# GpSimd takes the tokens' low part, the half sum and the residual of the scan stage from VectorE, and ScalarE rounds the tokens at step 13

### What is the reference?

```python
def step(h, inp):
    dt_t, B_t, C_t, x_t = inp
    dA = jnp.exp(dt_t[..., None] * A)
    h = dA * h + (dt_t * x_t)[..., None] * B_t[:, None, :]
    y = jnp.einsum('bdn,bn->bd', h, C_t)
    return (h, y)
...
mf = mamba_block(x, f_in_w, ...)
out_f = layernorm(x + mf, ln_f_g, ln_f_b)
mb = mamba_block(jnp.flip(x, axis=1), b_in_w, ...)
out_b = jnp.flip(mb, axis=1)
h = 0.5 * (out_f + layernorm(x + out_b, ln_b_g, ln_b_b))
ff = jax.nn.gelu(h @ ffn_w1.T + ffn_b1) @ ffn_w2.T + ffn_b2
return layernorm(h + ff, ln_ff_g, ln_ff_b)
```

### What does the change do?

The low part of the tokens, the half sum and the residual of pairs 0 to 2 are made by GpSimd. The two that VectorE made with one instruction of three inputs become two on GpSimd: the bias is added to one input in its place, ahead, and the sum follows. The half sum now stands right behind the norm at step 13, and the residual right behind the norm at step 8. ScalarE rounds the tokens at step 13 of a unit and GpSimd makes the low part at step 15, where both stood at step 3. The last pair's half sum and residual stay with VectorE. The last stage takes over semaphores of the token stage, which frees some for the new signals.

```diff
-SPLIT_TOKENS = 3
+SPLIT_TOKENS = 13
...
-            nc.vector.wait_ge(s.x_high.sem, s.x_high.at(n - 1, d + 1))
-            nc.vector.tensor_tensor(part(M.xl), tokens_of(n, d), part(M.xh), ALU.subtract).then_inc(s.x_low.sem, 1)
+            nc.gpsimd.wait_ge(s.x_high.sem, s.x_high.at(n - 1, d + 1))
+            nc.gpsimd.tensor_tensor(part(M.xl), tokens_of(n, d), part(M.xh), ALU.subtract).then_inc(s.x_low.sem, 1)
...
+            def shift_f(n):
+
+                pool.wait_ge(nrm[LN_F].sem, nrm[LN_F].at(n))
+                nc.gpsimd.tensor_scalar(cg[:, 0], cg[:, 0], S.b_half[:], None, ALU.add).then_inc(shifted.sem, 1)
+
+            def half_sum(n):
+
+                pool.wait_ge(shifted.sem, shifted.at(n))
+                pool.wait_ge(nrm[LN_B].sem, nrm[LN_B].at(n))
+                pool.wait_ge(cen[LN_FF].sem, cen[LN_FF].at(n - 1))
+                nc.gpsimd.tensor_tensor(h2[:], cg[:, 0], cg[:, 1], ALU.add).then_inc(s.h2.sem, 1)
+
+            def shift_h(n):
+
+                nc.gpsimd.tensor_scalar(h_of(n), h_of(n), col(S, "ff_b"), None, ALU.add).then_inc(h_shifted.sem, 1)
+
+            def residual(n):
+
+                pool.wait_ge(nrm[LN_FF].sem, nrm[LN_FF].at(n))
+                pool.wait_ge(h_shifted.sem, h_shifted.at(n))
+                nc.gpsimd.tensor_tensor(h_of(n), h_of(n), cg[:, LN_FF % 2], ALU.add).then_inc(s.hn.sem, 1)
+
             def unit(n, d):
                 ahead = (n, d) != last_unit
                 for k in range(NS):
@@ -1596,10 +1627,18 @@
                         gate(*preceding(n, d))
                     elif k == 8 and d == 1 and n:
                         norm(LN_FF, n - 1)
+                        residual(n - 1)
+                    elif k == 3 and d == 1 and n:
+                        shift_h(n - 1)
                     elif k == 13 and d == 1:
                         norm(LN_F, n)
+                    elif k == 14 and d == 1 and n < G - 1:
+                        shift_f(n)
                     elif k == 13 and n:
                         norm(LN_B, n - 1)
+                        half_sum(n - 1)
+                    if n + 1 < G and k == SPLIT_TOKENS + 2:
+                        M.split_tokens(nc.gpsimd, n + 1, d)
...
-                    if n + 1 < G and k == SPLIT_TOKENS:
-                        M.split_tokens(nc.vector, n + 1, d)
...
-                    if d == 1 and n and k == 9:
-                        residual(n - 1)
-                    elif d == 0 and n > 1 and k == 5:
+                    if d == 0 and n > 1 and k == 5:
                         token_sums(n - 2)
-                    elif d == 0 and n and k == 14:
-                        half_sum(n - 1)
```

More of the change, by code:

```diff
@@ L82, in __init__ @@
         self.sem = ctx.enter_context(nc.semaphore(name))
-        self.per, self.unit = per, unit
+        self.per, self.unit, self.base = per, unit, 0
     def at(self, n, j=None):
-        return max(0, (n * self.per + (self.per if j is None else j)) * self.unit)
+        return self.base + max(0, (n * self.per + (self.per if j is None else j)) * self.unit)
+class Again(Signal):
+    def __init__(self, earlier, n):
+        self.sem, self.per, self.unit, self.base = earlier.sem, 1, 1, earlier.at(n)
 class Shared:
@@ L494, in tokens @@
         cleared = ctx.enter_context(nc.semaphore("tk_cleared"))
-        s = signals(ctx, nc, "tk", high=CH, low=CH, shifted=4 * CH, tok=CH, sq=1, var=1, log=1, rec=1, nrm=1, h=1,
+        s = S.tk = signals(S.ctx, nc, "tk", high=CH, low=CH, shifted=4 * CH, tok=CH, sq=1, var=1, log=1, rec=1, nrm=1, h=1,
                     cen=1, sq2=1, var2=1, log2=1, rec2=1, x=1)
@@ L1166, in layers @@
             for x in ("cg", "sq", "var", "log", "rec", "nrm"))
+        shifted = Signal(ctx, nc, "mb_shifted")
+        h_shifted = Signal(ctx, nc, "mb_h_shifted")
         M.nrm_x, M.log_x, M.log_f, M.yd, M.cg = nrm[LN_X], log[LN_X], log[LN_F], yd, cg
@@ L1932, in finish @@
         i_ps, var_ps = (ctx.enter_context(nc.psum_tensor(f"fi_{x}", [P, 2, 512], F32)) for x in ("i_ps", "var_ps"))
-        s = signals(ctx, nc, "fi", inv=1, hv=1, cen=1, sq=1, var=1, log=1, rec=1, nrm=1, res=1)
+        names = ("inv", "hv", "cen", "sq", "var", "log", "rec", "nrm", "res")
+        s = namedtuple("Signals", names)(*(Again(x, G - 1) for x in (
+            S.tk.h, S.tk.x, S.tk.cen, S.tk.sq, S.tk.var, S.tk.log, S.tk.rec, S.tk.nrm, S.tk.sq2)))
         stored = S.stored
@@ L2043, in vit_tower @@
         S = Shared()
-        S.G, S.B = G, B
+        S.G, S.B, S.ctx = G, B, ctx
         S.center, S.mean, S.ident = sb("center", [P, D]), sb("mean", [P, D]), sb("ident", [P, D])
```

### What does the profiler show before the change?

One profiled execution on the slowest core, in us unless ns is written; L12 is line 12 of the kernel. 1 busy time (PEld: TensorE's weight loads), 2 busy tenths in 40 slices (PEclk: granted clock), 3 DMA queues, 4 the chain that ended last, 5 costly groups with the idle time before them and its releaser, 6 DMA issues. The chain is left out here.

```text
span 759.5 us, 7417 instructions; the slowest of 8 cores (752.1 to 759.5 us)
## 1 busy us (share of the span) xinstructions
PE 586.2 (77%) x2149; PEld 369.4 (49%) x2149; DVE 619.6 (82%) x856; ACT 407.4 (54%) x720; POOL 352.0 (46%) x253
## 2 busy tenths in 40 slices
PE   4868957877966858867767887996869788979855
PEld 4757723335434424434433543542324467868654
DVE  6998259996997997798899599899897866889822
ACT  4223635733744845655565565575543378665623
POOL 2624045476366464439447437637542433333201
PEclk9887876857879989999998977787866799899997
DMA  8600341310320320050050051041000390000031
GB/s 244 226 0 1 84 131 70 106 65 1 82 89 1 78 95 1 1 142 30 1 142 29 0 129 44 0 128 58 0 0 1 128 315 1 1 0 2 1 85 43
DMA packets 13415, 48.55 MB, mean 64 GB/s; under 512 B 1638, under 2 KB 5163, under 8 KB 12478
## 3 DMA queue, kind: packets, MB, share of 16 engines
q1 hardware_dynamic: 12238, 47.29, 20.9%
q10 hardware_dynamic: 1136, 0.79, 0.4%
HBM read 46.01 MB, written 2.06 MB: 63 GB/s over the span
## 5 line engine op out<-in xcount | busy, mean ns | idle before, releaser
L1569 POOL TENSOR_TENSOR mb_rings<-scan 128x788 f32<-128x788 f32 x128 | 220.1, 1732 | 134.1 <-DVE mb_rings L1632 126.1
L1258 PE MATMUL mb_ps<-mb_rings,ident 128*128 128x394 f32 x512 | 238.3, 597 | 2.8 <-DVE mb_yd L1652 2.8
L1632 DVE TENSOR_TENSOR_SCAN mb_rings<-mb_ps,mb_rings 128x788 f32<-128x788 f32 x106 | 189.8, 1791 | 9.0 <-ACT mb_ps L1403 8.7
L1403 ACT ACTIVATE mb_ps<-scan,neg_a 128x394 f32<-128x394 f32 x212 | 117.5, 583 | 142.2 <-DVE mb_rings L1632 142.1
L1258 PEld LDWEIGHTS mb_ps<-mb_rings,ident 128*128 128x128 f32 x512 | 113.4, 227 | 62.2 <-issue 42.1
L1249 PE MATMUL mb_ps<-mb_bc,sel 96*128 96x394 bf16 x128 | 49.0, 383 | 112.0 <-DVE mb_rings L1643 108.6
L1643 DVE TENSOR_TENSOR mb_rings<-mb_rings,mb_ps 128x788 f32<-128x788 f32 x128 | 121.6, 950 | 16.7 <-PE mb_ps L1249 10.5
L1249 PEld LDWEIGHTS mb_ps<-mb_bc,sel 96*128 96x128 bf16 x128 | 12.7, 100 | 178.9 <-DVE mb_rings L1643 167.4
L1076 POOL TENSOR_TENSOR ex_gl<-mb_rings,ex_gh 128x394 fp32r<-128x394 f32 x31 | 35.5, 1144 | 62.4 <-ACT ex_gh L1070 62.4
L1632 DVE TENSOR_TENSOR_SCAN mb_rings<-scan,mb_rings 128x788 f32<-128x788 f32 x22 | 49.8, 2263 | 0.0
L686 POOL TENSOR_TENSOR tk_pl<-tk_pix,tk_ph 128x392 fp32r<-128x392 f32 x24 | 25.4, 1067 | 42.9 <-ACT tk_ph L647 36.7
(11 more groups left out here) (301 smaller groups left out, 1211.8 us busy)
## 6 DMA issues: line engine op xcount, KB each, us to landing
scan<-b_rows SPq DMA_DIRECT2D x32, 788.0 KB, 9.5
scan<-in_modes_w SPq DMA_DIRECT2D x4, 2048.0 KB
tk_pix<-in_pixels SPq DMA_DIRECT2D x4, 1176.0 KB, 9.5
mw<-in_moe_w SPq DMA_DIRECT2D x2, 1024.0 KB
scan<-in_tok_w SPq DMA_DIRECT2D x3, 384.0 KB, 6.5
mw<-in_taps SPq DMA_DIRECT2D x1, 1024.0 KB
out<-fi_res SPq DMA_DIRECT2D x4, 197.0 KB, 3.0
by_mode<-mx_rows SPq DMA_DIRECT2D x2, 256.0 KB, 2.6
```

The costliest lines, as they stand in the source:

```text
L1258: mm = nc.tensor.matmul(y_ps[:, half, 0:T], S.ident[:], hc[:, k % RING, half], start=(k == 0), stop=(k == NS - 1))
L1403: return nc.scalar.activation(out, dt[:, d, half], ACT.Exp, scale=S.neg_a[:, d, half, k:k + 1])
L1569: nc.gpsimd.tensor_tensor(db[:, k % RING], dtx[:, d], bs[:, k].unsqueeze(1).to_broadcast([P, 2, T]), ALU.mult).then_inc(s.db.sem, 1)
L1632: nc.vector.tensor_tensor_scan(hst[:, k % RING].rearrange("q h t -> q (h t)"), decays.place(S, (n, d, k)), db[:, k % RING].rearrange("q h ...
```

### How fast was the old version?

| | us |
|---|---|
| median of 3 runs (lowest, highest) | 758.99 (757.16, 760.94) |
| the profiled execution | 761.25 |
| its span on the slowest core, core 7 | 759.5 |
| VectorE busy in the span | 619.6 |
| TensorE matmuls busy | 586.2 |
| ScalarE busy | 407.4 |
| GpSimd busy | 352.0 |

### What was predicted before the run?

VectorE was taken to set the pace in the scan stage. 15 us of wait, 3.4 of low parts, 5.2 of half sums and 3.8 of residuals made 27 us; less 3 left 24: 735 us, range 726 to 749.

### Did it help?

New time over old: 0.9474, so faster.

| | before | changed | difference |
|---|---|---|---|
| median us, first measurement | 759.58 | 719.48 | 40.1 |
| median us, measured again beside the kernel before | 751.82 | 714.29 | 37.5 |
| profiled execution, us | 761.25 | 714.1 | |
| its span on the slowest core, us | 759.5 | 712.3 | 47.2 |

The kernel is faster. Executions in a second, slower state of the chip (one die at a lower clock, such as one of 740.77 us of the changed kernel with 0.76 on its second die) are left out of all medians here. The ratio of changed to before is 0.9474 (95% interval 0.94 to 0.9549) in the first measurement and 0.9501 (0.9453 to 0.9549) in the second. The forecast was 735 us with a range of 726 to 749.

What follows compares the result with a forecast made beforehand.

Steps and rivals of the forecast that it cites:

- The forecast's sum for the split: Scan stage, token split: an estimated 15 us of VectorE's wait for ScalarE's rounding, plus 3.4 us of low-part work.
- That VectorE sets the pace, and GpSimd has room: Scan stage: GpSimd idles 117.5 us before its drives, waiting for VectorE's scans; eighteen added instructions, 17 us, fit there.
- That VectorE's wait for the rounding, 20.9 us, asks for nothing: Before VectorE's low parts: most of 20.9 us idle returns, estimated 15 us; the following scan's decay still stands behind ScalarE's work.
- That TensorE starts its next convolution earlier: Scan stage: without the rounding wait VectorE's product comes at once, so TensorE, waiting for it, starts earlier; no separate size.
- That the low parts are 3.4 us of VectorE's work: Token split: six low parts moved to GpSimd take 3.4 us of work off VectorE.
- Half sum and residual, 9 us: Work taken off VectorE: three half sums of 1.75 us (5.2) and three residuals of 1.28 us (3.8).
- 3 us off for the two engines slowing each other: VectorE and GpSimd seem to slow each other, and a delayed drive at a unit's turn can hold a scan: 3 us deducted.
- The rival named ahead: Wait moves to next scan's decay, GpSimd's first drives slip 2 to 3 us in eight units: about 765 us; slower 0.03.

### Why was the prediction wrong in size?

The forecast was a gain of 24 us (735 us, range 726 to 749). The gain was 40.1 us, and 37.5 us when both kernels were measured again side by side. The main cause of the gain is the split of the tokens: moved alone, with half sum and residual left on VectorE, it saved 29.2 of the 37.5 us. VectorE no longer stands behind ScalarE's rounding in six units, and with that wait goes another one behind it, that of its product for TensorE. In the scan stage (from the first scan's start to the last one's end) VectorE's idle time fell from 47.7 to 22.0 us and its work from 429.2 to 418.8 us. The forecast's sum for the split was 18.4 us, 15 for the wait and 3.4 for the work.

- **That VectorE sets the pace, and GpSimd has room.** Right. GpSimd took over eighteen instructions, 18.9 us where the forecast had 17, and its idle time before the drives that waited for VectorE's scans fell from 126.1 us of the whole span to 68.4 us; it still waits for VectorE.
- **That VectorE's wait for the rounding, 20.9 us, asks for nothing, and about 15 us of it come back, the rest moving to the next scan's decay.** Right for the wait alone. With VectorE's low part two steps later and nothing else changed the 20.9 us were gone and the scans' wait for ScalarE rose from 8.7 to 14.1 us, which leaves 15.5. In the changed kernel it rose only to 11.7 us, 3 us better than forecast.
- **That TensorE starts its next convolution earlier.** This step failed: the forecast names it and puts nothing for it in the sum. The product that stands behind that convolution lost 8.7 of its 16.7 us of idle time, of it 7.0 of the 10.5 us in which it waited for TensorE. That it comes from the wait is shown: with the low part two steps later and nothing else changed the product's idle time fell to the same 8.0 us. All in all VectorE's idle time in the scan stage fell by 25.7 us, where the sum gave 15.
- **That the low parts are 3.4 us of VectorE's work, 0.57 us each.** True of the kernel before only, where the low part stands behind a wait of up to 4.24 us in which GpSimd had stopped too. Once the wait is gone the same instruction meets GpSimd's drives: it takes 1511 ns at step 5 and a mean of 1481 ns at step 15, 9.1 and 8.9 us in all. So the kernel whose wait alone was removed took 735.32 us, 16.5 us less than before: 23.0 us of idle time came back and 5.7 us of new work came with it. That this total is near the forecast's 15 is luck. With the low part late but on VectorE the kernel gained 8.6 us less than with it on GpSimd. Moving the low part to GpSimd, with its new place and that of the rounding, brought 12.7 us beyond the 16.5 (29.2 less 16.5), and not 3.4.
- **ScalarE's rounding at step 13.** The sum gave it nothing. With the rounding back at step 3 and the low part on GpSimd at step 5 the kernel took 717.16 us, 3.9 us less of a gain than the whole change. The intervals overlap; the trace shows 3.7 us more work of VectorE in the scan stage and 0.7 us more idle time, so most of the difference is not time in which VectorE waited for ScalarE.
- **Half sum and residual, 9 us.** Somewhat too much: alone they saved 6.1 us (2.7 to 10.2 by the interval). VectorE's polynomial took 2.1 us longer and its scans with decays in SBUF 3.5 us, both where they run beside GpSimd's drives.
- **3 us off for the two engines slowing each other.** The mechanism is real, and smaller in the whole change. VectorE's work fell by 10.4 us where the sum had 12.4, and GpSimd's drives took 1801 ns instead of 1732, on an engine that had room. Against the kernel that keeps the low part on VectorE without the wait, the change took a collision away.
- **The clock.** Not in the sum. In the first measurement the profiled execution of the kernel before had a granted clock of 0.84 to 0.87, that of the changed one 0.91 to 0.92. The token stage, which the change leaves as it was, ended 5.5 us later in the one of before, in the median of the cores. Where the kernel before took 751.82 us, the gain was 37.5.

Put together from the rows of the two traces: 17.9 us of the wait (20.9, less 3.0 that moved to the decays), 8.7 us before the product and 10.4 us of work make 37.0 us, as much as the scan stage became shorter. The forecast had 15, nothing, and 12.4 less 3. So two thirds of what is missing is the product's idle time.

The rival named ahead, that the wait would only move to the next decay and GpSimd's work would hold the drives, making 765 us, did not come about: 2.0 to 2.5 us of a wait of 4.24 us reappear at the decay, but the wait behind it for TensorE's convolution goes (the product's wait for TensorE fell from 10.5 to 3.5 us).

### What carries over to other kernels?

A wait of the engine that sets the pace is not always bounded by its own row. What the engine releases next comes earlier too, and a second wait that stood behind it can go with the first: here 8.7 us beside the 20.9. Before the sum is made, follow the timeline past the wait to the next one, and ask whether its releaser was itself held up.

The duration of an instruction that ends a wait is its price in a machine that stood still. If the wait goes and the instruction stays on its engine, look at what the neighbouring engine will be doing, and take the duration of an instruction of the same kind that does run beside it: here 1.28 and 1.75 us, the means of VectorE's residual and half sum in the profile before, were nearer to the price of the low part than its own 0.57 us.

Where an engine that sets the pace waits in program order for something that nobody needs soon, moving the instruction two steps later is the cheapest cure; one number brought 16.5 of the 37.5 us.

### What did the runs show of the hardware?

A VectorE instruction whose two large inputs both lie in SBUF waited for a drive of GpSimd under way. The low part took 570 ns with GpSimd idle. In the kernel that has it two steps later it took 1495 to 1521 ns all six times: each began 0.63 or 0.64 us into a drive of 1.7 us and ended 0.41 to 0.43 us after it. The scans with decays in SBUF took 1.79 us with GpSimd idle and up to 3.17 us beside drives, in the kernel before. Instructions with one input in PSUM did not change: the scan with its decays in PSUM took 1791 ns before and 1792 ns after, the product 950 and 949 ns, though GpSimd's busy time rose by 25.6 us.

One GpSimd instruction did not hold VectorE up: a bias addition with one tensor in SBUF. In the changed kernel, start and duration:

```profile
379.99 1.28 POOL L1609 TENSOR_SCALAR h<-h,cols 128x394 f32<-128x394 f32 x1
...
380.72 1.79 DVE L1671 TENSOR_TENSOR_SCAN mb_rings<-scan,mb_rings 128x788 f32<-128x788 f32 x1
```

The scan has both inputs in SBUF and took the 1.79 us of an idle GpSimd; so it was at four such meetings in the two traces of the changed kernel. Why is open.

The Trainium skill states on its page "SBUF — State Buffer", section "Who interferes with whom", that an instruction of VectorE with two SBUF inputs contends with a GpSimd instruction that reads SBUF, and that one with at most one SBUF input, outside the two-port modes, does not. The traces agree on the second half (1791 and 1792 ns), and on the first half for the drives (570 against 1495 to 1521 ns). At the bias addition, which reads SBUF too, they differ from it: 1.79 us, no longer than alone.
